# Expert loop of an audio tower: the first weights kept on chip and copied per pair, the second fetched per pair

**Profiler page.** The page is one execution under the profiler, slowest core; times in us unless marked ns, Lnnn a source line. Parts: engine busy times, 40 slices in busy tenths (PEclk is TensorE's granted clock), DMA queues, the critical chain, the costliest instruction groups (busy, mean ns, idle before and its releaser), DMA issues. The chain is left out here.

```text
span 603.1 us, 10514 instructions
## 1 busy us (share of the span) xinstructions
PE 436.5 (72%) x3106; PEld 401.9 (67%) x3106; DVE 425.1 (70%) x889; ACT 283.7 (47%) x704; POOL 317.1 (53%) x284
## 2 busy tenths in 40 slices
PE   4979998989997878968965343303322499999995
PEld 4978998988995876966963331203312398888884
DVE  6687775643676998948988999994269745555554
ACT  3446667657655656656747238013500143433330
POOL 3665460044577949819949955472028777710000
PEclk9989999999998898898988558555555599999998
DMA  4001420000000000000200201102180466655551
GB/s 142 27 26 51 172 32 1 2 1 2 1 1 28 8 2 11 25 1 2 71 1 0 70 2 40 30 0 64 35 238 1 129 180 192 196 168 156 151 154 39
DMA packets 37314, 36.95 MB, mean 61 GB/s; under 512 B 7228, under 2 KB 26844, under 8 KB 37132
## 3 DMA queue, kind: packets, MB, share of 16 engines
q1 hardware_dynamic: 35612, 32.82, 18.3%
q0 software_dynamic: 1504, 3.08, 2.2%
q10 hardware_dynamic: 144, 0.38, 0.2%
HBM read 27.00 MB, written 9.27 MB: 60 GB/s over the span
## 5 line engine op out<-in xcount | busy, mean ns | idle before, releaser
L1142 PE MATMUL scores_ps<-nT_all 128*128 128x128 f32 x576 | 74.1, 280 | 8.2 <-ACT expo L578 8.2
L473 POOL TENSOR_TENSOR pool_products<-pool_probs,values 128x1024 f32<-128x1024 f32 x24 | 55.5, 2347 | 46.3 <-DVE pool_probs L959 46.3
L1151 PE MATMUL pv_ps<-n_aug,expo 128*128 128x129 f32 x576 | 76.2, 284 | 2.8 <-ACT pv_sb L587 2.8
L1142 PEld LDWEIGHTS scores_ps<-nT_all 128*128 128x128 f32 x576 | 70.3, 196 | 10.1 <-ACT expo L578 9.0
L1151 PEld LDWEIGHTS pv_ps<-n_aug,expo 128*128 128x128 f32 x576 | 71.4, 199 | 3.7 <-issue 3.1
L1466 PE MATMUL y_ps<-w_sb,hidden_T 128*128 x432 | 58.9, 279 | 4.3 <-DVE y_bias L1647 2.4
L463 POOL TENSOR_TENSOR pool_products<-queries_keys 128x1024 f32<-128x1024 f32 x24 | 55.9, 2366 | 11.4 <-ACT values L644 11.4
L1457 PE MATMUL hT_ps<-xT_sorted,w_now 128*128 x432 | 59.8, 282 | 1.5 <-DVE hidden_T L1638 0.7
L578 ACT ACTIVATE expo<-scores_ps,shift_col 128x384 f32<-128x384 f32 x96 | 53.5, 576 | 14.7 <-PE scores_ps L1142 11.5
L1466 PEld LDWEIGHTS y_ps<-w_sb,hidden_T 128*128 128x128 f32 x432 | 52.5, 192 | 7.3 <-issue 7.1
L1422 POOL DMA_INDIRECT h_all<-expert_rows,source x47 | 47.7, 1014 | 17.1 <-issue 8.8
(11 more groups left out here) (230 smaller groups left out, 1052.4 us busy)
## 6 DMA issues: line engine op xcount, KB each, us to landing
w_now<-w SPq DMA_DIRECT2D x54, 256.0 KB, 3.1
expert_rows<-h_all SPq DMA_DIRECT2D x6, 512.0 KB, 4.3
out<-y SPq DMA_DIRECT2D x46, 64.0 KB
x_in<-xT SPq DMA_DIRECT2D x7, 375.0 KB, 3.0
h_rows<-h SPq DMA_DIRECT2D x5, 512.0 KB, 3.3
w_sb<-w SPq DMA_DIRECT2D x1, 2048.0 KB, 8.0
h_all<-expert_rows,source POOLq DMA_INDIRECT x47
tokw_sb<-tok_w SPq DMA_DIRECT2D x3, 192.0 KB, 5.3
```

Of the source, the lines that this page charges most:

```text
L473: pool.tensor_tensor(pooled[:, n, :].rearrange("p (h c m) -> p h c m", h=HEADS, m=SEQS), pool_probs[:, n].unsqueeze(2).broadcast_to([P, HE ...
L1142: last = pe.matmul(bank[:, m * P:(m + 1) * P], nT_all[:, l, at:at + P], nT_all[:, l, j * P:(j + 1) * P], start=True, stop=True)
L1151: last = pe.matmul(pv_ps[:, 0:D + 1], expo[l % 2][:, m, :], n_aug[:, l, m, :], start=(m == 0), stop=(m == POS - 1))
```

**Old kernel.**

| | us |
|---|---|
| median of 3 runs | 605.76 (605.48 to 606.06) |
| the profiled execution, its time | 604.85 |
| its span | 603.1 |
| TensorE busy (PE) | 436.5 (72%) |
| VectorE busy (DVE) | 425.1 (70%) |
| ScalarE busy (ACT) | 283.7 (47%) |
| GpSimd busy (POOL) | 317.1 (53%) |
| first and last start of the up-projection's matmuls | 477.6 and 593.1 |
| first and last start of the down-projection's matmuls | 482.0 and 598.0 |

**Reference program.**

```python
def _L1_ffn_ref(x, Wg, bg, W1, b1, W2, b2):      # x: (8, 748, 128), E = 8, FF = 512
    xf = x.reshape(-1, d)
    probs = softmax(xf @ Wg + bg)
    pmax = max(probs, axis=-1)
    routes = argmax(probs, axis=-1)
    xs = xf * pmax[:, None]
    for e in range(E):
        h = relu(xs @ W1[e] + b1[e])
        y = h @ W2[e] + b2[e]
        out_tok = where((routes == e)[:, None], y, out_tok)
    order = argsort(routes)
    return out_tok[order].reshape(b, s, d)

h = _L0_tok_ref(x, L0_tok_kernel)                # convolution and a gated scan: (8, 748, 128)
h = h + _L0_attn_ref(_layernorm(h))              # softmax(x x^T) x * x, in each sequence
h = h + _L0_ffn_ref(_layernorm(h), ...)
h = h + _L1_attn_ref(_layernorm(h), ...)         # 8 heads, over the 8 sequences
h = h + _L1_ffn_ref(_layernorm(h), Wg, bg, W1, b1, W2, b2)
```

**Modification.** w1 of all experts (2 MB) is loaded to the chip once, where w2 was. ScalarE copies w1 of the pair's expert, at an address from a register, into one of three slots, two pairs ahead. w2 of the pair's expert is fetched by DMA into one of four slots, each of which comes free when the down-projection four pairs before is done. TensorE now takes w1 and w2 from fixed addresses; only the tile's address still comes from a register, and it reads only the words of tiles. Stores of y now follow five turns behind the fetches where they followed seven.

```diff
--- before.py
+++ after.py
@@ -115,7 +115,7 @@
         qkvb_sb = sb("qkvb_sb", [P, QKV])
         gatew_sb = sb("gatew_sb", [P, EXPERTS])
         gateb_sb = sb("gateb_sb", [P, EXPERTS])
-        w2_sb = sb("w2_sb", [P, EXPERTS, FC, D])
+        w1_sb = sb("w1_sb", [P, EXPERTS, FF])
         b2_sb = sb("b2_sb", [P, EXPERTS, D])
         b1_col = sb("b1_by_row", [P, EXPERTS * FC])
         onehot = sb("onehot", [P, POS, SEQS, EXPERTS])
@@ -318,7 +318,7 @@
                     for b in range(2, SEQS):
                         sp.wait_ge(x_split, b)
                         sp.dma_start(x_in[b % 2][:], xT[b]).then_inc(x_loaded[b % 2], 16)
-                    sp.dma_start(w2_sb[:], w2).then_inc(s_wx, 16)
+                    sp.dma_start(w1_sb[:], w1).then_inc(s_wx, 16)
                     sp.dma_start(b2_sb[:], b2.partition_broadcast(P)).then_inc(s_wx, 16)
                     sp.dma_start(b1_col[:], b1.rearrange("e (c p) -> p (e c)", p=P),
                                  allow_slow_non_contiguous=True).then_inc(s_wx, 16)
@@ -1321,8 +1321,9 @@
             row = sc("row", [P, PAIRS])
 
             y = sc("y", [P, TILES, D])
-            W1_SLOTS, DEEP = 4, 3
+            W1_SLOTS, W2_SLOTS, DEEP, AHEAD_W1 = 3, 4, 3, 2
             w1_now = [sc(f"w1_now{u}", [P, FC, P]) for u in range(W1_SLOTS)]
+            w2_now = [sc(f"w2_now{u}", [P, FC, D]) for u in range(W2_SLOTS)]
             x_sorted = h_all[:].rearrange("p i l d -> p (i l) d")
             xT = sc("xT_sorted", [P, TILES, P])
             hidT = [sc(f"hidden_T{u}", [P, FC, P]) for u in range(DEEP)]
@@ -1336,7 +1337,8 @@
             r_made, k_made = sem("one_hot_r_made"), sem("one_hot_k_made")
             s_inv, s_source = sem("sources_summed"), sem("sources_ready")
             s_pairs, s_dvec, s_poolc = sem("pairs_listed"), sem("vector_order_c"), sem("gpsimd_order_c")
-            w1_loaded = [sem(f"w1_loaded{u}") for u in range(W1_SLOTS)]
+            w2_loaded = [sem(f"w2_loaded{u}") for u in range(W2_SLOTS)]
+            w1_copied = sem("w1_copied")
             y_loaded, s_out = sem("h_rows_loaded"), sem("out_stored")
             gathered = [sem(f"rows_gathered{u}") for u in range(GROUP)]
             x_done, xT_ready = sem("x_transposed"), sem("xT_ready")
@@ -1383,17 +1385,17 @@
 
                     sp.wait_ge(s_pairs, 1)
                     experts_word = packed_words(sp, experts_of, EXP_BITS, SPAN)
-                    behind = W1_SLOTS + 3
+                    behind = W2_SLOTS + 1
                     for t0, n in groups(PAIRS):
                         word = experts_word(t0)
                         for u in range(n):
                             t = t0 + u
                             e = entry(sp, word, EXP_BITS, u + BACK, EXPERTS - 1)
-                            if t >= W1_SLOTS:
-                                sp.wait_ge(up_done, t - W1_SLOTS + 1)
-                            sp.dma_start(w1_now[t % W1_SLOTS][:].rearrange("p c f -> p (c f)"),
-                                         w1[:, bass.ds(e, 1), :].rearrange("p o f -> p (o f)")
-                                         ).then_inc(w1_loaded[t % W1_SLOTS], 16)
+                            if t >= W2_SLOTS:
+                                sp.wait_ge(down_done, t - W2_SLOTS + 1)
+                            sp.dma_start(w2_now[t % W2_SLOTS][:].rearrange("p c d -> p (c d)"),
+                                         w2[:, bass.ds(e, 1)].rearrange("p o c d -> p (o c d)")
+                                         ).then_inc(w2_loaded[t % W2_SLOTS], 16)
                             if t - behind >= LAG:
                                 store(t - behind)
                     for q in range(PAIRS - behind, PAIRS):
@@ -1447,9 +1449,9 @@
                             pe.wait_ge(xT_ready, k - 1)
                         pe.transpose(x_ps[k % 2][:, 0:P], x_sorted[:, k, :], ident[:]).then_inc(x_done, 1)
 
-                    def up(t, e_word, k):
+                    def up(t, k):
                         pe.wait_ge(xT_ready, min(t + 1, TILES))
-                        pe.wait_ge(w1_loaded[t % W1_SLOTS], 16 * (t // W1_SLOTS + 1))
+                        pe.wait_ge(w1_copied, t + 1)
                         if t >= DEEP:
                             wait_hidden(pe, t - DEEP)
                         moving = xT[:, bass.ds(k, 1), :].rearrange("p o t -> p (o t)")
@@ -1458,32 +1460,32 @@
                                              w1_now[t % W1_SLOTS][:, c, :], moving, start=True, stop=True)
                         last.then_inc(up_done, 1)
 
-                    def down(t, e):
+                    def down(t):
                         wait_hidden(pe, t)
+                        pe.wait_ge(w2_loaded[t % W2_SLOTS], 16 * (t // W2_SLOTS + 1))
                         if t >= 2:
                             pe.wait_ge(y_read, t - 1)
                         for c in range(FC):
                             last = pe.matmul(y_ps[t % 2][:, 0:D], hidT[t % DEEP][:, c, :],
-                                             w2_sb[:, bass.ds(e, 1), c, :].rearrange("p o d -> p (o d)"),
+                                             w2_now[t % W2_SLOTS][:, c, :],
                                              start=(c == 0), stop=(c == FC - 1))
                         last.then_inc(down_done, 1)
 
                     transpose_x(0)
                     transpose_x(1)
-                    pe.wait_ge(s_wx, 48)
                     pe.wait_ge(s_pairs, 2)
-                    experts_word = packed_words(pe, experts_of, EXP_BITS, SPAN)
                     tiles_word = packed_words(pe, tiles_of, TILE_BITS, GROUP)
                     for t0, n in groups(PAIRS + 2):
-                        e_word, k_word = experts_word(t0), tiles_word(t0 + BACK)
+                        if t0 < PAIRS:
+                            k_word = tiles_word(t0 + BACK)
                         for u in range(n):
                             t = t0 + u
                             if t + 2 < TILES:
                                 transpose_x(t + 2)
                             if t < PAIRS:
-                                up(t, e_word, entry(pe, k_word, TILE_BITS, u, TILES - 1))
+                                up(t, entry(pe, k_word, TILE_BITS, u, TILES - 1))
                             if t >= 2:
-                                down(t - 2, entry(pe, e_word, EXP_BITS, u + BACK - 2, EXPERTS - 1))
+                                down(t - 2)
 
                 @block.scalar
                 def _(act):
@@ -1503,19 +1505,31 @@
                                                   ACT.Relu, bias=b1_col[:, bass.ds(e * FC + c, 1)])
                         last.then_inc(even_ready, 1)
 
+                    def copy_w1(t, e):
+                        if t >= W1_SLOTS:
+                            act.wait_ge(up_done, t - W1_SLOTS + 1)
+                        act.activation(w1_now[t % W1_SLOTS][:].rearrange("p c f -> p (c f)"),
+                                       w1_sb[:, bass.ds(e, 1), :].rearrange("p o f -> p (o f)"),
+                                       ACT.Copy).then_inc(w1_copied, 1)
+
                     keep_xT(0)
                     keep_xT(1)
                     act.wait_ge(s_wx, 48)
                     act.wait_ge(s_pairs, 1)
                     experts_word = packed_words(act, experts_of, EXP_BITS, SPAN)
+                    word = experts_word(0)
+                    for t in range(AHEAD_W1):
+                        copy_w1(t, entry(act, word, EXP_BITS, t + BACK, EXPERTS - 1))
                     for t0, n in groups(PAIRS):
-                        word = experts_word(t0)
+                        word = experts_word(t0 + AHEAD_W1)
                         for u in range(n):
                             t = t0 + u
                             if t + 2 < TILES:
                                 keep_xT(t + 2)
+                            if t + AHEAD_W1 < PAIRS:
+                                copy_w1(t + AHEAD_W1, entry(act, word, EXP_BITS, u + BACK, EXPERTS - 1))
                             if t % 2 == 0:
-                                hidden(t, entry(act, word, EXP_BITS, u + BACK, EXPERTS - 1))
+                                hidden(t, entry(act, word, EXP_BITS, u + BACK - AHEAD_W1, EXPERTS - 1))
 
                 @block.vector
                 def _(dve):
```

**Predicted.** The prediction took TensorE, waiting for its own sequencer, to bound the expert loop. A little over half of 11.8 us of idle, about 6.5 us, would return, giving 599.5 us, 80% range 595.0 to 604.5.

**After the run.** Run time went down by 1.7%.

| | before | after |
|---|---|---|
| median of 4 runs, us | 605.91 (605.48 to 606.32) | 596.21 (593.80 to 597.04) |
| ratio, 95% interval | | 0.9833 (0.9804 to 0.9863) |
| profiled execution, us | 604.85 | 597.04 |
| its span, us | 603.1 | 595.2 |
| start of the first up-projection to start of the last (53 turns), us | 477.56 to 592.25: 114.69 | 478.61 to 584.13: 105.52 |

The kernel became 9.7 us faster. In the two profiled executions the loop is 9.2 us shorter, and it starts 1.05 us later. The first transposition of a sorted tile is later too, at 471.8 against 470.0 us, so the delay comes from the stages ahead of the loop; its cause stays open. The profiled execution of the kernel after is the slowest of its four.

What follows compares the result with a forecast made beforehand.

Steps and rivals of the forecast that it cites:

- The tensor engine sets the pace, and its waits are for its own sequencer; the change gives idle time back: Expert loop: TensorE paces; address arithmetic, 14 us over 54 pairs, goes, but only idle time returns; chance of faster 0.85.
- A little over half of the 11.8 us, 6.5 us: Between 480 and 590 us, weight loads idled 5.2 + 3.3 + 3.3 us for "issue"; about 6.5 us would return.
- Hardly for another engine: In the expert loop between 480 and 590 us, weight loads were said to wait hardly for any engine but TensorE's sequencer.
- ScalarE's copies fit in its waits, and may give a part back: Loop: copies make 38 us against 69 us of ScalarE's waits for TensorE; slack shrinks to some 0.6 us a pair.
- the bound of 0.77 us: Most that one 128x512 ScalarE copy per pair should take, estimated in proportion from a 128x384 activation of 0.576 us.
- w2 should not be waited for, and the strongest way to slower is ScalarE as the pace: Loop: w2 requested about four pairs ahead; rival: ScalarE paces, about 0.1 us a pair slower, 611 us; chance of slower 0.09.
- The removed word load: TensorE's loop: the change removes one of two packed words fetched for every four pairs; no separate size was given.

**Why the prediction was right, and what its sum had undersized.**

Taking the address work and the experts' word out of TensorE's program alone, with nothing else of the change, gave 596.0 us against 606.1; putting both back into the kernel after gave 607.9. With a third bank of sums, which moves the wait one pair away, the kernel before took 593.3 us with all the register work in place. Register work and the word cost 9.7 us with two banks and some 1.9 us with three (593.3 - 591.4, not clear of noise).

- **"The tensor engine sets the pace, and its waits are for its own sequencer; the change gives idle time back."** Right in direction, and TensorE did set the pace. The forecast was 599.5 us with a range of 595.0 to 604.5, and 596.2 us was measured; that it fell inside owes something to the width of the range, as the next step shows.
- **"A little over half of the 11.8 us, 6.5 us."** This term was mis-sized. In the same stretch of the trace the weight loads' waits for "issue" fell from 11.8 to 3.5 us, by 8.3 us, and from the first up-projection to the last the loop became 114.69 - 105.52 = 9.2 us shorter. I had no ground for one half: I took the sequencer for a stream that partly runs ahead of the matmuls, which held, but did not ask what stood between the wait for VectorE and the first matmul.
- **"Hardly for another engine."** This step, that TensorE hardly waited for another engine, failed in substance. The profile names "issue" for the gap before a down-projection, but the gap began with VectorE's late read of the bank. A read that ended at 543.05 us was followed by TensorE's semaphore instruction at 543.1, three register operations at 543.2 to 543.4 and the first weight load at 543.48, 0.43 us after the read; after the change the load came right behind the semaphore instruction, 0.11 us after the read. The gaps at the start of each group, 6.6 of the 11.8 us, have the same origin: with the third bank, which moves that wait one pair away, the kernel before keeps 1.2 us of them, with all its register work and both word loads. The third bank took 4.8 us from the kernel after too (591.44 against 596.21), which shows that a wait for VectorE was left there. The Trainium skill, "Perfetto Trace Analysis", section "Per-engine timelines", says that an instruction of the sequencer alone waits for its semaphores in the sequencer, whereas a matmul is put in a wait queue and the sequencer goes on; and that the profile reports only the execution of the former, not its wait. The trace agrees on the former: the semaphore instruction that waits for VectorE shows 51 ns in all of its 52 records, the register operations 36 and 46 ns, none of them a wait, and the time appears as "issue". It is on such an instruction that the wait stands in both kernels, not on the matmul.
- **"ScalarE's copies fit in its waits, and may give a part back."** The fit was right: the copy took 0.639 us, below the bound of 0.77 us, and ScalarE's waits for TensorE fell from 69 to 33 us. Nothing was given back: 596.0 us without copies, 596.2 us with them.
- **"w2 should not be waited for, and the strongest way to slower is ScalarE as the pace."** w2 was not waited for, and ScalarE did not set the pace. The fetches kept their size and their lead, and no wait for them is among those of the loop's window from 480 to 590 us; with w2 on chip and only TensorE's program changed the time was the same, 596.0 us. Each gap before a down-projection that was left ended 0.11 to 0.12 us after a read of VectorE.
- **The removed word load** is the part that stays open: with it kept and the addresses fixed the kernel took 598.2 us, 2.2 us more than without it, which the intervals don't separate.

**What to carry to other kernels.**

When a gap is put down to issue, look for a semaphore instruction of the same engine just ahead of it, and at what stands between it and the next matmul. Register arithmetic behind such a wait costs time twice here: 0.32 us between the wait and the first weight load (0.43 - 0.11), and then again where the sequencer, now late, comes to its word loads. Where no wait held the sequencer it was nearly free. Before data is moved about to make addresses constant, try another bank so that the wait falls away; one more bank of sums in the kernel before gave 593.3 us, without a copy or a changed fetch, against 596.2 us for the whole rearrangement, and both together 591.4 us. A look at both is worth more than either, as the gains overlap: 9.7 and 12.5 us apart, 14.5 us together (605.9 - 591.4).

**What the runs showed of the hardware that I had not expected.**

The same 324 register operations on TensorE, with one word load for every four pairs, cost 9.7 us or some 1.9 us, by whether a semaphore wait held the sequencer in front of them. The Trainium skill, "PSUM — Partial Sum Buffer", section "Engine vs sequencer instructions", says that semaphore operations and the like run on the sequencer and are another class than those that go to an engine's datapath. The trace agrees: the semaphore and register instructions have records of their own, apart from the weight loads. The distance from VectorE's read to the next weight load was 0.43 us with three register instructions between, and 0.11 us without. And VectorE pauses too: in the kernel after it stood idle for 1.18 us ahead of a read at 537.44 us, which the profile puts to TensorE. Its two packed words, which it loads once in four pairs, are loaded just ahead of this pause and in it:

```profile
L1361 DVEq TENSOR_LOAD <-experts_of x1: 307/307/307, 535.9 to 535.9; - x1
L1361 DVEq TENSOR_LOAD <-tiles_of x1: 304/304/304, 536.6 to 536.6; - x1
```

The kernel before has 8 such pauses between 480 and 590 us, 9.4 us in all, put to "issue", and 4 more, 4.7 us, put to TensorE. That the loads cause them is inferred and was not tried.
